# Node passes in turns of two 128-node blocks, and merge addresses loaded by fours, in a two-layer graph network

## What was changed

Each turn of a node pass handles W = 2 blocks (25 turns of 2, so 50 blocks, of which the last is padding). The buffers are twice as wide; the norms' one-column operations become two-column ones, with the fused scalar_tensor_tensor of the Newton step split in two; the first feed-forward layers multiply each weight tile with 256 columns at once; additions run over both blocks. The PSUM tiles `ph` are no longer one for each lane: both turns use both, with waits (`banks_free`). A tile `pp` holds the products of 256 columns for two blocks, and `sums` is gone. In the last pass two stages of the weave move. In the merge, four addresses come in one load for each engine.

```diff
+W = 2
+TURNS = -(-BLOCKS // W)
+NBLK = TURNS * W
...
 # merge_ends, on VectorE; TensorE likewise
-                places = [dve.value_load(eregs[0:1, bass.ds(number(turn), 1), 1:2], min_val=QC,
-                                         max_val=BLOCKS * QC) for turn in turns]
+                places = values_of(nc, "DVE", eregs[0:1, 1, bass.ds(number(turns[0]) + EFIRST, len(turns))], BLOCKS * QC)
...
 # WEAVES
-             ("new", "attend"), ("older", "out_2"), ("old", "ffn_2"), ("new", "attended"),
-             ("new", "norm_ff"), ("older", "y_out"), ("new", "ffn_1"), ("old", "ffn_out"), ("old", "norm_out"),
-             ("new", "ffn_1b")),
+             ("older", "gate"), ("older", "out_1b"), ("new", "attend"), ("old", "ffn_2"), ("new", "attended"),
+             ("older", "out_2"), ("new", "norm_ff"), ("new", "ffn_1"), ("older", "y_out"), ("old", "ffn_out"),
+             ("old", "norm_out"), ("new", "ffn_1b")),
...
 # PSUM
-        pt = [ps(f"pt{i}", [P, 512]) for i in range(2)]
-        if kind == "last":
-            sums = [ps(f"sums{i}", [P, 512]) for i in range(2)]
+        pt = [ps(f"pt{i}", [P, 2 * W * P]) for i in range(2)]
+        pp = [ps(f"pp{i}", [P, W * D]) for i in range(2)]
         ph = [ps(f"ph{i}", [P, 1024]) for i in range(2)]
...
 # norm, on VectorE
                 for n in range(NEWTON):
-                    step(v.scalar_tensor_tensor(out=yy[:, i, :], in0=rs[:, i, :], scalar=minus_half[:, i, 0:1],
-                                                in1=rs[:, i, :], op0=ALU.mult, op1=ALU.mult),
-                         turn, f"{tag}_square{n}")
+                    step(v.tensor_tensor(yy[:, i, :], rs[:, i, :], rs[:, i, :], ALU.mult), turn, f"{tag}_square{n}")
+                    step(v.tensor_tensor(yy[:, i, :], yy[:, i, :], minus_half[:, i, :], ALU.mult), turn,
+                         f"{tag}_scaled{n}")
                     step(v.scalar_tensor_tensor(out=rs[:, i, :], in0=yy[:, i, :], scalar=1.5, in1=rs[:, i, :],
                                                 op0=ALU.add, op1=ALU.mult), turn, f"{tag}_newton{n}")
...
 # TensorE
-            def hidden(turn, w, name, bank):
+            def hidden(turn, mat, name, bank):
 
                 i = turn[0]
-                for c in range(bank * BANK, (bank + 1) * BANK):
+                for c in (2 * bank, 2 * bank + 1):
+                    at = (c % BANK) * W * P
                     for half in range(2):
-                        mm = t.matmul(ph[i][:, c * P:(c + 1) * P], w[:, half, c * P:(c + 1) * P],
-                                      xt[:, i, half * P:(half + 1) * P], start=(half == 0), stop=(half == 1))
+                        mm = t.matmul(ph[bank // 2][:, at:at + W * P], mat[:, half, c * P:(c + 1) * P],
+                                      xt[:, i, half * W * P:(half + 1) * W * P], start=(half == 0), stop=(half == 1))
                 pe_p.tick(mm, turn, f"{name}_{bank}")
...
+            def banks_free(turn, bank, stage):
+
+                users = {"qkv": [(1, act_p, "gelu{}")] if kind == "middle" else [],
+                         "ffn": ([(-2, dve_p, "q{}")] if kind == "middle" else [(-2, act_p, "gelu_out{}")]),
+                         "out": [(1, act_p, "gelu{}")]}[stage]
+                for n, progress, name in users:
+                    other = later(turn, n)
+                    if exists(other):
+                        place = bank // 2 if progress is dve_p else 2 * bank + 1
+                        progress.wait(pe, other, name.format(place))
+                if stage == "qkv" and kind == "first" and exists(later(turn, -1)):
+                    dve_p.wait(pe, later(turn, -1), f"q{bank // 2}")
```

More of the change, by code:

```diff
@@ L37 @@
 LAST = N - (BLOCKS - 1) * P
+W = 2
+TURNS = -(-BLOCKS // W)
+NBLK = TURNS * W
+assert TURNS % 2 == 1 and NBLK - BLOCKS == 1
 G = 8
@@ L390, in _ @@
             sp.wait_ge(s_v, at["erel"])
-            sp.dma_start(dram["eregs"], eregs_i[:, :]).then_inc(s_estore, 16)
+            with nc.allow_non_contiguous_dma(reason="one address of every pair of a tile and a block"):
+                sp.dma_start(dram["eregs"][:, EFIRST:EFIRST + P].rearrange("w p -> p w"), eregs_i[:, :])\
+                    .then_inc(s_estore, 16)
             sp.wait_ge(s_store, 16 * 8)
@@ L1093, in body @@
             def body(turns):
-                tiles = [pe.value_load(eregs[0:1, bass.ds(number(turn), 1), 0:1], min_val=0, max_val=(ETILES - 1) * QC)
-                         for turn in turns]
+                tiles = values_of(nc, "PE", eregs[0:1, 0, bass.ds(number(turns[0]) + EFIRST, len(turns))],
+                                  (ETILES - 1) * QC)
                 for turn, at_ in zip(turns, tiles):
@@ L1292, in exists @@
         def exists(turn):
-            return turn[1] is not None or 0 <= 2 * turn[2] + turn[0] < BLOCKS
+            return turn[1] is not None or 0 <= 2 * turn[2] + turn[0] < TURNS
         def woven(do, turn):
@@ L1304, in blocks_of @@
                 woven(do, later((0, None, 0), b))
-            with eng.Fori(2, BLOCKS // 2) as k:
+            with eng.Fori(2, TURNS // 2) as k:
                 for lane in range(2):
                     woven(do, (lane, k, 0))
-            for b in range(BLOCKS - 1, BLOCKS + 2):
+            for b in range(TURNS - 1, TURNS + 2):
                 woven(do, later((0, None, 0), b))
-        assert BLOCKS % 2 == 1
         def number(turn, scale=1):
@@ L1338, in _, with rows_of, load @@
         def _(sp):
-            def load(turn, first=False, rows=P):
+            def rows_of(table, turn, cut=slice(0, D)):
+                return table[bass.ds(number(turn, W * P), W * P), cut].rearrange("(w p) d -> p w d", p=P)
+            def load(turn, first=False, final=False):
                 lane = turn[0]
                 before = later(turn, -2)
-                at = bass.ds(number(turn, P), rows)
-                full = bass.ds(number(turn, P), P)
                 if kind != "middle":
                     if not first:
-                        dve_p.wait(sp, before, "in_normed" if kind == "first" else "h_x", beside=s_zero)
-                    sp.dma_start(x[0:rows, lane, :], a["x"][at, :]).then_inc(s_x[lane], 16)
+                        dve_p.wait(sp, before, "in_normed1" if kind == "first" else "h_x", beside=s_zero)
+                    if final:
+                        sp.dma_start(x[0:LAST, lane, 0, :], a["x"][(TURNS - 1) * W * P:N, :]).then_inc(s_x[lane], 16)
+                    else:
+                        sp.dma_start(x[:, lane, :, :], rows_of(a["x"], turn)).then_inc(s_x[lane], 16)
                 if kind != "first":
@@ L1368, in one @@
                 if exists(later(turn, 1)):
-                    load(later(turn, 1), first=b is not None and b < 1, rows=LAST if b == BLOCKS - 2 else P)
+                    load(later(turn, 1), first=b is not None and b < 1, final=b == TURNS - 2)
                 if kind != "last":
@@ L1378, in _ @@
                 one(later((0, None, 0), b), b)
-            with sp.Fori(2, BLOCKS // 2 - 1) as k:
+            with sp.Fori(2, TURNS // 2 - 1) as k:
                 for lane in range(2):
                     one((lane, k, 0))
-            for b in range(BLOCKS - 3, BLOCKS + 2):
+            for b in range(TURNS - 3, TURNS + 2):
                 one(later((0, None, 0), b), b)
@@ L1405, in norm @@
                 i = turn[0]
[L1406 to L1411, removed]
+                for w in range(W):
+                    dve_p.tick(v.bn_stats(out=st[:, i, w, :], in_=rows[:, w, :]), turn, f"{tag}_stats{w}")
+                dve_p.wait(dve, turn, f"{tag}_stats{W - 1}", beside=s_weights)
+                for w in range(W):
+                    dve_p.tick(v.bn_aggr(out=mv[:, i, w, :], in_=st[:, i, w, :]), turn, f"{tag}_moments{w}")
+                dve_p.wait(dve, turn, f"{tag}_moments{W - 1}", beside=s_weights)
+                dve_p.tick(v.tensor_scalar(var[:, i, :], mv[:, i, :, 1], EPS, None, ALU.add), turn, f"{tag}_var")
+                step(v.tensor_scalar(minus_half[:, i, :], mv[:, i, :, 1], EPS, -0.5, ALU.add, ALU.mult),
                      turn, f"{tag}_minus_half")
@@ L1442, in do @@
                     pe_p.wait(dve, turn, "in_p")
-                    step(v.tensor_tensor(hi, prod, b_in[:, :], ALU.add), turn, "h")
+                    step(v.tensor_tensor(hi, prod, each(b_in[:, :]), ALU.add), turn, "h")
                 elif stage == "norm_q":
@@ L1446, in do @@
                 elif stage == "qkv_out":
-                    pe_p.wait(dve, turn, "qkv")
                     stored_before(dve, s_kvout, turn)
[L1449 to L1453, removed]
+                    q = qc[:, bass.ds(number(turn, W * D), W * D)].rearrange("p (w d) -> p w d", w=W)
+                    for w in range(W):
+                        pe_p.wait(dve, turn, f"qkv{w}")
+                        dve_p.tick(v.tensor_tensor(kv_out[:, i, w, :], ph[w][:, D:3 * D], b_qkv[:, D:3 * D], ALU.add),
+                                   turn, f"kv{w}")
```

(126 more changed lines are left out.)

159 lines of the change are left out of this document (86 added, 73 removed).

## The computation

```python
x = x + gnn(layernorm(x), edges)          # below
x = x + ffn(layernorm(x))                 # gate, top half of the nodes, gelu(x @ w1 + b1) @ w2 + b2
# gnn:
h = x @ w_in + b_in
for l in range(2):
    xn = layernorm(h) * ln1_g[l] + ln1_b[l]
    q, k, v = xn @ wq[l] + bq[l], xn @ wk[l] + bk[l], xn @ wv[l] + bv[l]      # 256 x 256 each
    attn = softmax over the edges of a node of (q[dst] . k[src]) / sqrt(32), 8 heads
    h = h + segment_sum(attn * v[src], dst) @ wo[l] + bo[l]
    h = h + gelu((layernorm(h) * ln2_g[l] + ln2_b[l]) @ w1[l] + b1[l]) @ w2[l] + b2[l]   # 256 -> 1024 -> 256
```

## Where the time went without the edit

| what | value |
|---|---|
| measured, 3 executions | 5024.07 us median (5010.68 to 5032.35) |
| the profiled execution | 5033.94 us, span 5032.2 us |
| busy over the span | PE 79%, DVE 75%, ACT 40%, POOL 38% |
| first pass, 200 to 500 us | 32 blocks; Newton operations of 219 and 159 ns on one column |
| middle pass, 2200 to 2600 us | 26 blocks |
| last pass, 4200 to 4800 us | 34 blocks; first-layer matmuls 136.1 us for 1088 records |
| merge of layer 1, 1760 to 1940 us | 61 additions into acc |

### One profiled run, no edit

One profiled execution on the slowest core, in us unless ns is written; L12 is line 12 of the kernel. 1 busy time (PEld: TensorE's weight loads), 2 busy tenths in 40 slices (PEclk: granted clock), 3 DMA queues, 4 the chain that ended last, 5 costly groups with the idle time before them and its releaser, 6 DMA issues. The chain is left out here.

```text
span 5032.2 us, 98238 instructions
## 1 busy us (share of the span) xinstructions
PE 3996.8 (79%) x20040; PEld 2720.0 (54%) x20041; DVE 3766.3 (75%) x10283; ACT 1989.3 (40%) x5821; POOL 1929.5 (38%) x1734
## 2 busy tenths in 40 slices
PE   2666788888888846888887888888888469999994
PEld 1333455555455524666665555555554258888883
DVE  5888788898888945666666898899898446666665
ACT  0111255555555511222222555555555124444441
POOL 1000477777777700000004777777777000000000
PEclk8778899999999967999998999999999679999997
DMA  3111577777777701111114777777777010000001
GB/s 69 57 55 56 156 209 215 208 217 213 207 212 214 207 15 56 42 47 42 42 42 133 215 216 212 211 217 219 213 215 203 15 59 22 22 22 22 23 23 51
DMA packets 350247, 616.01 MB, mean 122 GB/s; under 512 B 109990, under 2 KB 201446, under 8 KB 350022
## 3 DMA queue, kind: packets, MB, share of 16 engines
q0 software_dynamic: 136960, 447.68, 30.3%
q1 hardware_dynamic: 213222, 167.60, 11.4%
HBM read 563.05 MB, written 52.83 MB: 122 GB/s over the span
## 5 line engine op out<-in xcount | busy, mean ns | idle before, releaser
L661 POOL DMA_INDIRECT edge_kv<-kv,edge_idx x1664 | 1885.0, 1133 | 1751.5 <-DMA edge_idx<-step_src 1244.9
L840 PE MATMUL edge_sums<-edge_kv,edge_sel 128*128 128x272 f32 x3328 | 982.3, 418 | 144.3 <-ACT edge_sums L908 112.5
L793 PE MATMUL edge_q<-qc,edge_spread 128*128 x3328 | 922.8, 400 | 169.5 <-DVE edge_kv L703 140.9
L907 ACT COPY acc<-edge_sums x1664 | 642.7, 386 | 894.5 <-PE edge_sums L840 731.6
L793 PEld LDWEIGHTS edge_q<-qc,edge_spread 128*128 128x128 f32 x3328 | 579.8, 191 | 443.8 <-issue 384.8
L840 PEld LDWEIGHTS edge_sums<-edge_kv,edge_sel 128*128 128x128 f32 x3328 | 568.0, 190 | 439.7 <-issue 361.1
L703 DVE TENSOR_TENSOR edge_kv<-edge_kv,edge_q 128x512 f32<-128x512 f32 x832 | 565.6, 680 | 250.2 <-DMA edge_kv<-kv,edge_idx 236.3
L908 ACT COPY edge_sums<-edge_blank 128x272 f32 x1664 | 658.0, 395 | 0.0
L752 DVE TENSOR_TENSOR edge_kv<-edge_kv 128x512 f32<-128x512 f32 x832 | 565.3, 679 | 0.6 <-ACT edge_kv L897 0.6
L710 DVE TENSOR_REDUCE edge_score<-edge_kv 128x16 f32<-128x512 f32 x832 | 560.3, 673 | 0.2
L1720 POOL IOTA final_node_i<- 128x49 int32 x1 | 0.2, 172 | 893.8 <-ACTq L71 893.8
(11 more groups left out here) (348 smaller groups left out, 5220.9 us busy)
## 6 DMA issues: line engine op xcount, KB each, us to landing
edge_rel<-step_rel SPq DMA_DIRECT2D x208, 256.0 KB
edge_kv<-kv,edge_idx POOLq DMA_INDIRECT x1664, 3.8
edge_flags<-step_flags SPq DMA_DIRECT2D x416, 32.0 KB
kv<-first_kv_out SPq DMA_DIRECT2D x49, 256.0 KB
kv<-middle_kv_out SPq DMA_DIRECT2D x49, 256.0 KB
end_rows<-edge_ends SPq DMA_DIRECT2D x416, 8.5 KB
h<-first_h SPq DMA_DIRECT2D x49, 128.0 KB
middle_h_in<-h SPq DMA_DIRECT2D x49, 128.0 KB
```

Source lines behind the costliest of these rows:

```text
L661: nc.gpsimd.indirect_dma_start(kv[:, turn[0], j, 0:KV], None, dram["kv"], bass.IndirectOffsetOnAxis(ap=idx[:, turn[0], j:j + 1], axis=0)). ...
L793: mm = t.matmul(psq[m % QBUFS][:, j % 2, :], spread[:, turn[0] % 2, j * P:(j + 1) * P], qc[:, bass.ds(at[j % 2], D)], start=True, stop=True)
L840: pe_p.tick(t.matmul(psa[:, bass.ds(place[j % 2], QC)], sel[:, j, :], kv[:, turn[0], j, D:ROW], start=False, stop=True, skip_group_check=T ...
L907: s.copy(acc[:, bass.ds(at, QC)], psa[:, bass.ds(bank, QC)])
```

## Expected

VectorE was taken to pace the first node pass, TensorE the middle and last. Terms of -85, -130, -35 and -40 us summed to -290, of which 280 were taken: 4745 us, range 4670 to 4850.

## Measured

New time over old: 0.9386, so faster.

The kernel after takes 4711.9 us (median of 8 runs, 4699.42 to 4720.41) beside 5020.8 us before; the ratio is 0.9386, 95% interval 0.937 to 0.9401.

A forecast was written before the change was run, and what follows sets the result against it.

The forecast's parts named there:

- four terms: Whole kernel: first pass -85 us, middle pass -130, last pass -35, merges -40; sum -290, of which 280 were taken.
- 0.9 us a block and norm: Norms: two-column small operations take about 2.8 us for two blocks, against about 2.3 for one; saves 0.9 us each.
- First pass, forecast -85: First node pass: VectorE-paced, shorter norms and wide additions save -85 us over 50 blocks instead of 49, less a longer ramp.
- the pace of 7.3 us a block: First pass: twice 0.9 us from norms and 0.25 from wide additions bring 9.4 us a block to about 7.3.
- Middle pass, forecast -130: Middle node pass: TensorE-paced, 15.4 us a block falls to 12.3; less padded block and ramp, -130 us.
- the wait for the normed rows would go: Middle pass: transposes' 48.4 us wait over 26 blocks nearly goes; 7.2 us second layer covers about 5.2 of addition and norm.
- The step on the matmuls: Middle pass: 256-column matmuls at 226 ns, half as many as 128-column ones at 149 ns, save 1.2 us a block.
- its pace of 12.3 us a block: Middle pass: wider matmuls and the nearly vanished transposes' wait bring 15.4 us a block to 12.3.
- Last pass, forecast -35: Last node pass: 0.8 us a block plus half the waits, less 16 us for padding and some 20 for ramps: -35.
- half of 1.5 us of waits a block would go: Last pass: half of TensorE's 1.5 us of waits a block saved, beside 0.8 us a block of other gain.
- The shared hidden banks: Node passes: TensorE waiting some 7 us on 50 turns for GELUs and table loads, with ramps and padding, gives about 5080 us.
- Merges, forecast -40: Merges: a quarter as many address loads cut VectorE's 36.4 us of issue, -20 us in each of two layers.

## Looking back

### Why the prediction held, and where it did not

The forecast was 4745 us (4670 to 4850), 0.95 for faster; 4711.9 us was measured, 309 us less than before where 280 were forecast. The direction and the main mechanism were right. Of its four terms, two were too small by a quarter or less, one was right, and one was three times too large; inside the middle one a cause was put in the wrong place. So that the total came within 33 us is in part luck, as the misses went both ways.

**The main cause is the norm over two columns.** The small operations of a norm cost nearly the same on two columns as on one: the last of a Newton round took 159 ns on one and 161 on two. With them alone put back to one column, everything else kept, the kernel takes 4915.8 us: 204 of the 309 us are lost. The prediction had named this for the first pass, at 0.9 us a block and norm. 75 us are measured there, 1.5 us for each of 50 paired norms, or 0.75 a block and norm. It had not summed what shorter norms are worth where TensorE sets the pace: 60 us in the middle pass and 70 in the last. With one-column norms TensorE waits on average 1.5 us more in a turn of either pass, and in most turns of the last pass the 16 matmuls behind the wait take 5.3 us instead of 3.6.

**First pass, forecast -85, measured -110 us.** The step that was short is the pace of 7.3 us a block; it is 6.7 to 6.8 (280 us for about 41 blocks). The norms were not what was short: 0.9 us a block and norm were forecast and 0.75 measured. It was the rest of pairing, put at 0.25 us a block for wide additions alone: with one-column norms the pass is still 35 us shorter than before (518.4 against 553.4), 0.7 us a block. VectorE's idle time fell too, from 1.7 to 1.1 us a block (72 us over 43 blocks, 44 us over 41), which the forecast had left alone.

**Middle pass, forecast -130, measured -149 us.** That the wait for the normed rows would go, as the second layer of two blocks covers it, was right: 48.4 us in 400 us before, 0.0 in 340 us after. The step on the matmuls failed. It took 149 ns for a 128-column matmul against 226 for a 256-column one and counted 1.2 us a block for the width. With the narrow matmuls put back in the new kernel, they take 119 ns and the whole kernel is only 13 us slower. The 149 ns belonged to the granted clock of 0.94 in a pass where TensorE kept waiting; once the waits were gone the clock was 1.00 and the narrow form was nearly as fast. The chip's two levels are 1.2 and 2.4 GHz, and a granted clock of 0.94 is a mean over both: before, about every other block had a group of 16 narrow matmuls that took up to 3.7 us instead of 2.05 (one of 3.26 us ran at a granted clock of 0.59), and such a block lasted about 15.9 us, the others about 14.8. So of the 60 us (1.2 x 50) the width gave about 6, and the clock, as an estimate from these blocks, some 30. That the pass came near its forecast all the same is luck: the wait for ScalarE's copy, which the forecast named but left out of its pace of 12.3 us a block, fell from 0.9 to 0.6 us a block, and the pace came to 11.8.

The Trainium skill, "TensorE: Matmul & The Clock Gate", section "What's actually happening", says that the throttled state is the default and that activity releases it. By that, a wait can cost clock behind it, and the runs agree: with one-column norms a wait of 3.17 us was followed by 16 matmuls in 5.30 us at a clock of 0.68, where they take 3.62 us at 1.00. But behind another wait, of 3.16 us, the clock stayed at 1.00, so the length of the wait alone does not decide it; what does is not shown.

**Last pass, forecast -35, measured -11 us.** The step that failed is that half of 1.5 us of waits a block would go. TensorE's busy time a block fell from 16.1 to 15.6 us, by 0.6 where 0.8 was forecast (the router's narrow matmuls had run at 117 ns and not at 125), but it waits 49.7 us in 18 turns, 1.4 us a block where it had been 1.5. The cause is the order of the weave. Both second layers now write the product tiles `pp`, and the router layer's second product comes after the second layer of the other pair of blocks, where before it came ahead of it; VectorE still takes its result (`y_out`) before it starts the next norm. With `y_out` put behind that norm, the kernel takes 4658.5 us, 53 us less, the wait for that norm is 0.0, and the pass is 61 us shorter than before the change. A forecast from totals of waits could not see this; the order of stages in the diff showed it, read against the lengths: 1.7 us for `y_out` and 5.2 for sum and norm, against 5.3 us from the end of that product until TensorE needs the norm.

**The shared hidden banks**, the way in which the forecast said that the time might end on the slow side (7 us a turn), cost nothing that shows: the first-layer matmuls of the router have no idle time ahead of them, and those of the graph layers wait only for ScalarE's copy of the normed rows, 1.1 us a turn.

**Merges, forecast -40, measured -38 us** (150.7 to 130.9, and 146.4 to 128.2). With addresses loaded by fours, VectorE's idle time ahead of the additions and one-hots of one merge fell from 55.2 to 34.4 us: 36.4 us of issue became 9.3, while the wait for TensorE rose from 9.9 to 20.3. This was read from the two traces alone, and the merge was not undone by itself.

With narrow matmuls and one-column norms both put back and the turns of two blocks kept, 37 us of the gain are left in the first pass and 87 in the middle. What stays open is how these divide between wide additions, fewer waits and the clock.

### What to carry to other kernels

Where an engine runs chains of operations on one column per partition, put two or more blocks in neighbouring columns before anything else: the operations cost nearly the same, and it can pay even where another engine sets the pace, if that one waits for the end of the chain. Before crediting a wider matmul from two rows, see that both were taken at the same granted clock. When a turn is doubled, go through the order of stages again: a stage that must wait for a late product should not stand ahead of one whose input is ready.

### What was not expected of the hardware

A 128-column float32 matmul whose weights are loaded anew each time costs within 4% of half a 256-column one when TensorE is kept busy: 119 against 229/2 ns in the middle pass, at a granted clock of 1.00. Halving the weight loads of these layers bought some 13 us in 4712. And a wait of TensorE that is short beside its turn can cost clock: where one-column norms made it grow from 1.65 to 3.2 us a turn of the last pass, ten of 13 turns ran their next 16 matmuls in up to 5.3 us instead of 3.6, and lasted 1.3 us longer than the other three. In the middle pass such slow groups cost only 0.3 us a turn, since TensorE would have waited for VectorE in that time.
